# Feed-forward of a decoder layer: the second Hadamard transform as plain float32 products from two alternating buffers

### Which function is being tuned?

```python
def hbitlinear(x, w, bits):
    xh = fwht(x)                    # Walsh-Hadamard transform, divided by sqrt(n)
    xq = act_quant(xh, bits)        # per token, absmax, 8 bits
    wq = weight_quant(w)            # ternary, one scale
    return jnp.einsum('bsh,oh->bso', xq, wq)
...
h = hbitlinear(hidden_states, w_up, ACT_BITS)      # 512 -> 1024
h = jnp.square(jax.nn.relu(h))
out = hbitlinear(h, w_down, ACT_BITS)              # 1024 -> 512
```

### What does the change do?

The split of `v` is left out. `v` exists twice, and windows use the two buffers in turn (`v[n % 2]`); the writer of a buffer waits for the products of the window two before. W multiplies `v` in float32 by the float32 matrix, which the loader's buffer `h_raw` holds and which now stays allocated; the first transform keeps the float32r matrix. Step S is gone on ScalarE, VectorE and GpSimd. The hardware loop is gone too: all windows are written out.

```diff
-        h_raw = sb("h_raw", [P, KD * D])
+        h_raw = F["h_raw"]
...
-        sq, sums, v = (sb(n, [P, M, 512]) for n in ("sq", "sums", "v"))
-        u = [sb("u_" + n, [P, M, 512], F32R) for n in ("hi", "lo")]
+        sq, sums = (sb(n, [P, M, 512]) for n in ("sq", "sums"))
+        v = [sb(f"v{i}", [P, M, 512]) for i in range(2)]
...
+        h_full = F["h_raw"][:, :].rearrange("p (k n) -> p k n", k=KD)
...
-            with eng.Fori(2, GROUPS - 3) as n:
-                window(n, True, True, True, True, True)
-            for n in range(GROUPS - 3, GROUPS + 1):
+            for n in range(2, GROUPS + 1):
                 edge(n)
...
             def U(n, half):
                 if half == 0:
                     if not is_at(n, 0):
-                        pool.wait_ge(v_done[0], n)
+                        for half in range(2):
+                            pool.wait_ge(v_done[half], n)
...
-                pool.tensor_tensor(v[:, 2:4], sums[:, 0:2], sums[:, 2:4], ALU.subtract).then_inc(v_done[1], 1)
-
-            def S(n):
-                pool.wait_ge(u_hi, 2 * n + 2)
-                alone(pool, lone["pool"])
-                pool.tensor_tensor(u[1][:, 2:4], v[:, 2:4], u[0][:, 2:4].bitcast(F32),
-                                   ALU.subtract).then_inc(u_ready[1], 1)
...
+                if n >= 2:
+                    pool.wait_ge(w_done, 2 * GT * (n - 1))
+                    alone(pool, lone["pool"])
+                pool.tensor_tensor(v[n % 2][:, 2:4], sums[:, 0:2], sums[:, 2:4], ALU.subtract).then_inc(v_done[1], 1)
...
-            def S(n):
-                if not is_at(n, 0):
-                    act.wait_ge(w_done, 2 * GT * n)
-                for half in range(2):
-                    act.wait_ge(v_done[half], n + 1)
-                    act.activation(u[0][:, 2 * half:2 * half + 2], v[:, 2 * half:2 * half + 2],
-                                   ACT.Copy).then_inc(u_hi, 1)
...
-                dve.tensor_tensor(v[:, 0:2], sums[:, 0:2], sums[:, 2:4], ALU.add).then_inc(v_done[0], 1)
-
-            def S(n):
-                dve.wait_ge(u_hi, 2 * n + 1)
-                dve.tensor_tensor(u[1][:, 0:2], v[:, 0:2], u[0][:, 0:2].bitcast(F32),
-                                  ALU.subtract).then_inc(u_ready[0], 1)
+                if n >= 2:
+                    dve.wait_ge(w_done, 2 * GT * (n - 1))
+                dve.tensor_tensor(v[n % 2][:, 0:2], sums[:, 0:2], sums[:, 2:4], ALU.add).then_inc(v_done[0], 1)
...
             def W(s, i, n):
                 for half in range(2):
-                    pe.wait_ge(u_ready[half], n + 1)
+                    pe.wait_ge(v_done[half], n + 1)
...
                 for m in range(M):
                     for k in range(2):
-                        for part in range(2):
-                            at = k * 256 + i * P
-                            mm = pe.matmul(w_ps[m // 2][:, m % 2 * 256:(m % 2 + 1) * 256],
-                                           u[part][:, m, at:at + P], h3[:, k, 0:256],
-                                           start=(k == 0 and part == 0), stop=(k == 1 and part == 1))
+                        at = k * 256 + i * P
+                        mm = pe.matmul(w_ps[m // 2][:, m % 2 * 256:(m % 2 + 1) * 256],
+                                       v[n % 2][:, m, at:at + P], h_full[:, k, 0:256], start=(k == 0), stop=(k == 1))
```

More of the change, by code:

```diff
@@ L1741, in feed_forward @@
         v_done = [sem(f"v_done{i}") for i in range(2)]
-        u_ready = [sem(f"u_ready{i}") for i in range(2)]
-        u_hi, w_done = sem("u_hi"), sem("w_done")
+        w_done = sem("w_done")
         small = sem("small")
@@ L1759, in tile_of_X, with over_windows @@
             return X[:, bass.ds(s, 1), :].rearrange("p a n -> p (a n)")
-        def over_windows(eng, T, H1, H2, Q, U, V, S, W, R1, R2, D1, D2):
+        def over_windows(eng, T, H1, H2, Q, U, V, W, R1, R2, D1, D2):
             def window(n, down, second, up, first, after):
@@ L1806, in window @@
                     Q(a + 1, 1)
-                if up:
-                    S(n + 1)
                 if second:
@@ L1857, in V @@
                 alone(pool, lone["pool"])
-                pool.tensor_tensor(v[:, 2:4], sums[:, 0:2], sums[:, 2:4], ALU.subtract).then_inc(v_done[1], 1)
-            def S(n):
-                pool.wait_ge(u_hi, 2 * n + 2)
-                alone(pool, lone["pool"])
-                pool.tensor_tensor(u[1][:, 2:4], v[:, 2:4], u[0][:, 2:4].bitcast(F32),
-                                   ALU.subtract).then_inc(u_ready[1], 1)
-            over_windows(pool, nothing, nothing, nothing, nothing, U, V, S, nothing, nothing, nothing,
+                if n >= 2:
+                    pool.wait_ge(w_done, 2 * GT * (n - 1))
+                    alone(pool, lone["pool"])
+                pool.tensor_tensor(v[n % 2][:, 2:4], sums[:, 0:2], sums[:, 2:4], ALU.subtract).then_inc(v_done[1], 1)
+            over_windows(pool, nothing, nothing, nothing, nothing, U, V, nothing, nothing, nothing,
                          nothing, nothing)
@@ L1927, in D1 @@
                 act.activation(q2T[:, :, :], r3(turn2_ps[:, :], P), ACT.Copy).then_inc(q2_copied, 1)
-            over_windows(act, T, nothing, H2, Q, U, nothing, S, nothing, nothing, R2, D1, nothing)
+            over_windows(act, T, nothing, H2, Q, U, nothing, nothing, nothing, R2, D1, nothing)
         @block.vector
@@ L2013, in D2 @@
                                          op0=ALU.mult, op1=ALU.add).then_inc(result_ready, 1)
-            over_windows(dve, T, H1, H2, nothing, nothing, V, S, nothing, R1, R2, nothing, D2)
+            over_windows(dve, T, H1, H2, nothing, nothing, V, nothing, R1, R2, nothing, D2)
         @block.tensor
@@ L2086, in D2 @@
                 mm.then_inc(down_done, 1)
-            over_windows(pe, T, H1, nothing, Q, U, nothing, nothing, W, nothing, nothing, D1, D2)
+            over_windows(pe, T, H1, nothing, Q, U, nothing, W, nothing, nothing, D1, D2)
 def decoder_layer(nc, d, out):
@@ L2154, in decoder_layer @@
                  "shift": sb("shift", [P, TILES]), "magic": sb("magic", [P, 1]),
-                 "scale_w": sb("scale_w", [P, 2]), "h": sb("h", [P, KD * D], F32R),
+                 "scale_w": sb("scale_w", [P, 2]), "h": sb("h", [P, KD * D], F32R), "h_raw": sb("h_raw", [P, KD * D]),
                  "t": [sb("up_t", [P, D * FF // P], BF16), sb("down_t", [P, D * FF // P], BF16)]}
```

### Where does the old version spend its time?

How to read it: one execution, slowest core, us unless ns; L and a number is a source line. 1 busy time by engine, 2 the same in 40 slices (tenths; PEclk the granted TensorE clock), 3 DMA queues, 4 the chain that set the end, 5 groups by cost and what they waited for, 6 DMA issues and landing times. The chain is left out here.

```text
span 2146.4 us, 34006 instructions
## 1 busy us (share of the span) xinstructions
PE 1954.3 (91%) x11470; PEld 1645.5 (77%) x11470; DVE 1424.7 (66%) x3420; ACT 1006.0 (47%) x2390; POOL 571.2 (27%) x510
## 2 busy tenths in 40 slices
PE   4999999999999999979995699999999999936886
PEld 3999999999999999858884477777777777724664
DVE  6566666666666666566654567676667676664885
ACT  3454545454545454453333344444444444454763
POOL 0232323232323232200000133333333333202432
PEclk9999999999999999879997699999999999977998
DMA  4101010101010101034421200000000000020000
GB/s 178 50 21 50 20 49 20 49 20 49 20 49 20 49 20 59 20 128 158 149 89 41 81 23 20 2 20 22 2 20 2 22 20 0 1 98 1 21 25 35
DMA packets 33412, 92.25 MB, mean 43 GB/s; under 512 B 3024, under 2 KB 4688, under 8 KB 31568
## 3 DMA queue, kind: packets, MB, share of 16 engines
q1 hardware_dynamic: 33360, 91.58, 11.8%
HBM read 66.41 MB, written 25.17 MB: 43 GB/s over the span
## 5 line engine op out<-in xcount | busy, mean ns | idle before, releaser
L1307 POOL TENSOR_TENSOR head_raw<-head_raw,x_rr 128x512 f32<-128x512 f32 x128 | 133.4, 1042 | 307.5 <-DVE x_rr L1390 307.5
L1340 ACT ACTIVATE head_raw<-head_raw,x_nb 128x256 f32<-128x256 f32 x256 | 128.5, 503 | 96.1 <-DVE x_nb L1410 96.1
L48 PE MATMUL a_bank<-a_wv_hi,xT_hi 128*128 128x256 f32 x512 | 144.5, 282 | 0.0
L49 PE MATMUL a_bank<-a_wv_lo,xT_hi 128*128 128x256 f32 x512 | 142.8, 279 | 0.0
L50 PE MATMUL a_bank<-a_wv_hi,xT_lo 128*128 128x256 f32 x512 | 142.7, 279 | 0.0
L365 POOL TENSOR_TENSOR a_prob<-a_prob,a_rr 128x512 f32<-128x512 f32 x64 | 67.3, 1073 | 259.1 <-DVE a_rr L573 259.1
L1405 DVE CUSTOM_DVE_ANT_0 head_raw<-x_s,t_mask 128x256 f32<-128x256 f32 x256 | 98.5, 422 | 51.2 <-PE x_s L50 44.7
L452 ACT ACTIVATE a_e<-a_bank 128x256 f32<-128x256 f32 x128 | 49.2, 384 | 176.3 <-PE a_bank L50 173.1
L472 ACT ACTIVATE a_prob<-a_prob,a_nb 128x128 f32<-128x128 f32 x256 | 99.3, 391 | 68.9 <-DVE a_nb L566 68.9
L535 DVE TENSOR_TENSOR a_kT_lo<-a_bank,a_kT_hi 128x512 fp32r<-128x512 f32 x64 | 44.3, 692 | 128.9 <-ACT a_kT_hi L454 128.9
L454 ACT ACTIVATE a_v_hi<-a_bank 128x512 fp32r<-128x512 f32 x64 | 38.3, 598 | 174.1 <-PE a_bank L50 174.1
(11 more groups left out here) (327 smaller groups left out, 6710.0 us busy)
## 6 DMA issues: line engine op xcount, KB each, us to landing
attT<-a_att SPq DMA_DIRECT2D x32, 512.0 KB, 2.6
head_raw<-attT SPq DMA_DIRECT2D x16, 1024.0 KB, 6.8
head_raw<-in_xw SPq DMA_DIRECT2D x8, 1024.0 KB, 4.8
X<-in_x SPq DMA_DIRECT2D x4, 1024.0 KB, 8.5
raw_q<-in_wq SPq DMA_DIRECT2D x8, 512.0 KB, 3.7
raw_k<-in_wk SPq DMA_DIRECT2D x8, 512.0 KB, 4.5
raw_v<-in_wv SPq DMA_DIRECT2D x8, 512.0 KB, 5.4
X<-in_wo SPq DMA_DIRECT2D x1, 4096.0 KB, 13.6
```

What stands on the lines that cost most here:

```text
L48: pe.matmul(out, lh, rh, start=first, stop=False)
L49: pe.matmul(out, lh, rl, start=False, stop=False)
L1307: pool.tensor_tensor(prob[:, t], prob[:, t], rr[:, t, :].unsqueeze(2).to_broadcast([P, 2, KEYS]), ALU.mult).then_inc(p_ready, 1)
L1340: ins = act.activation(prob[:, t, h, :], prob[:, t, h, :], ACT.Exp, bias=nb[:, t, h:h + 1], scale=X_SCALE, accum_out=rs[:, t, h:h + 1])
```

### How fast was the old version?

| | |
|---|---|
| Time of three runs | 2145.93, 2147.67, 2147.75 us; median 2147.67 |
| Span of the profiled execution, first to last instruction | 2146.4 us |
| TensorE busy | 1954.3 us, 91% |
| VectorE busy | 1424.7 us, 66% |
| ScalarE busy | 1006.0 us, 47% |
| GpSimd busy | 571.2 us, 27% |
| Mean granted TensorE clock, share of full speed | 0.959 |
| From 1910 to 2147 us: TensorE, VectorE, ScalarE, GpSimd busy | 161.28, 156.87, 143.17, 69.01 us of 237 |

### What was predicted before the run?

TensorE was taken to become the bound of the steady period. Some 4 to 5 us over five steady windows and about 5 us in fill and drain made roughly +10 us: 2157 us, range 2147 to 2171.

### Did it help?

The kernel needs nearly the same time, 0.37% more.

The changed kernel takes 2155.14 us (median of five runs, 2153.3 to 2156.04) against 2147.64 us for the kernel before: a ratio of 1.0037, 95% interval 1.0026 to 1.0047. It is 7.5 us slower.

A forecast was written before the change was run, and what follows sets the result against it.

The forecast's parts named there:

- The price of a product: Second transform's products: a plain 256-column product costs about 0.43 us against 0.24, a tile 3.4 us against 1.92.
- The steady period: Steady windows: a period of about 21.7 us, +0.9, some 4 to 5 us over five windows.
- The sum: Steady period: TensorE needs 17.57 + 3.0 = 20.6 us of 20.83 us, so it becomes the bound.
- what the relief is worth: Steady windows: without VectorE's 2.17 us subtraction and two ScalarE copies of 1.05 us, part of TensorE's 3.3 us idle vanishes.
- Fill and drain: Products in the chain: four or five tiles by 1.5 us, less 1 to 2 us for copies gone, about 5 us.
- a faster case: Whole kernel: near 2141 us if VectorE's relief closes nearly every TensorE gap and the drain keeps full clock; faster 0.09.

### Why was the prediction right?

**The main cause.** The second transform's products cost TensorE 1.5 us more per tile, and two tiles make a window. With plain products put into the kernel before and its split kept, it took 2153.55 us, 1.0032 times the kernel before (95% interval 1.0020 to 1.0043), where the changed kernel has 1.0037 (1.0026 to 1.0047). The changed kernel with the old load of TensorE took 2148.44 us, 1.0009 (0.9999 to 1.0018): without the dear products the loss is gone, with the two buffers of v, their waits and the written-out loop all in place. With the loop alone written out the ratio was 0.9999 (0.9989 to 1.0008).

**The price of a product: right.** From four plain records of 512 columns in another stage, 0.43 us was worked out for a 256-column product against 0.24 us for a split pair, 3.4 us per tile against 1.92. In the trace the 16 records of a tile last 3.62 to 3.67 us from first start to last end; with 16 float32r records in their place they last 2.15 us. The difference is 1.5 us. The Trainium skill, page FP8 and Floating Point Precision, section TensorE Precision Notes, says that true float32 makes four passes through the array; the trace is near that if a float32r product is one pass, which no run here shows: 0.43 us for a plain product of 256 columns against 0.12 us for one in float32r, 3.6 times.

**The steady period: right in kind, too small.** Forecast were a period of 21.7 us per window against 20.83, and 4 to 5 us more over five windows; measured were 22.18 us and 6.2 us. The sum took 17.57 + 3.0 us of TensorE's work and left about 1.1 us of idle; its busy time grew by 2.5 us and 2.1 us of idle stayed. The first tile's 1.5 us were nearly covered: the distance from its products to the second tile's grew by 0.4 us, the rest of the period by 1.0.

**The step that failed: what the relief is worth.** It was argued that VectorE's subtraction and ScalarE's copies delay the short steps that TensorE waits for, so that without them part of its idle vanishes. TensorE's idle did not hang on them. The subtraction was priced at 2.17 us, the mean of two kinds: 1.2 us alone, and 3.1 us in the steady windows, where it met GpSimd's. So VectorE was freed of more than was priced, and it still gained nothing:

- With the split left out and TensorE's load as it was, the period stayed at 20.73 us, against 20.8, though VectorE's work fell from 18.7 to 15.6 us. TensorE's four waits stayed at 3.3 us; VectorE's freed time became its own waits.
- The wait for the first tile's result to be read out (1.0 us) was closed by the products. It was gone with plain products and the split kept; with the split left out and cheap products it was 1.1 us. The read-out ended 7.1 us (7.06 to 7.15) after the tile's first product in all these kernels, however long its products took, for VectorE takes the maximum of that result only after the next window's butterflies. A longer tile fills time in which TensorE stood idle.
- The wait that stayed, for xq, the first transform's quantized result, grew from 1.1 to 1.3 us. In VectorE's fixed order the maximum of the first transform stands behind the two clips that make q2, the second transform's quantized result, and those wait 3.5 us for transposes out of the one q2 buffer. With two q2 buffers this wait of TensorE is zero, the period 20.79 us and the kernel 2148.05 us, 1.0007 (0.9997 to 1.0017). So TensorE's 20 us of work would fit in the old period; it is the products together with this chain that cost the time.

**A cost that was not seen: the relief made two engines collide.** Without the split's copies on ScalarE the squares come earlier that GpSimd's sums wait for. GpSimd's sum then starts 0.41 us before VectorE's second clip of q2, and the clip takes 1.37 us instead of 0.43. Where the clip began first, by 0.20 us in the kernel with plain products and the split kept, it took 0.43 us and the sum 1.34 instead of 1.27. Holding GpSimd back until the clip is done took the period from 22.18 to 21.6 us and the kernel to 2151.5 us, 1.0020 (1.0010 to 1.0030), with nothing else moved. The Trainium skill, page SBUF — State Buffer, section SBUF: two separate sides, describes a port pair that VectorE, for some of its instructions, and GpSimd share, held for a whole instruction by the one that starts first while the other blocks; the trace agrees, for the slow clip ends 0.29 us after the end of the sum that it met. The slow subtraction of the kernel before ends 1.08 us after GpSimd's, in both cases 0.14 us less than the instruction takes alone. How far the same overlap occurs in other executions of the kernel with plain products and the split kept is open: its profiled execution, in which the clip began first, was the fastest of seven, 2.2 us under its median.

**Fill and drain: too dear.** About 5 us were forecast for products that lie in the chain there; 0.9 us came. In the first window and in window 6, the first of the drain, the first tile's products do not lie in it: the second tile's products start 7.7 and 7.3 us after them with either kind of product, for the read-out sets that. The forecast also named a faster case, in which denser work holds the full clock through the drain, and that held in part: the drain's granted clock was 0.77 of full before and 0.88 after. Before (the stretch, its length, the busy times of TensorE, its weight loads, VectorE, ScalarE and GpSimd, then granted clock, DMA share and GB/s),

```profile
2101.39:2146.40 45.01, 27.29 (x140) 17.24 (x137) 23.39 (x54) 12.58 (x15) 6.15 (x2) 0.77 0.09 35
...
2108.72:2112.17 3.45, 3.45 (x17) 3.41 (x17) 2.70 (x6) 0.00 (x0) 0.00 (x0) 0.52 0.22 81
```

the second tile of window 6 waited 3.4 us, and then its cheap products ran at half clock and took 3.5 us. After, TensorE worked 1.5 us longer on the tile ahead, waited 1.9 us, and the dear products ran at full clock in 3.7 us:

```profile
2115.05:2118.58 3.53, 3.53 (x17) 3.02 (x18) 2.67 (x6) 0.00 (x0) 0.00 (x0) 1.00 0.21 79
```

In the first window the same tile's wait fell from 3.3 to 1.7 us and its granted clock rose from 0.55 to 1.00. In the last window the first tile's longer products did delay the second's, by 1.7 us, but the last down products ran at full clock in 1.9 us instead of at half clock in 3.55. The longer products thus filled idle time and kept the clock, and cost there nearly nothing; with the cheap products and no split the drain's clock was 0.77 as before (44.98 us).

That the total came so near the forecast of 2157 us is partly luck, because the two sizes were off in opposite ways: 1 to 2 us too little in the steady part, 4 us too much at the ends.

### What carries over to other kernels?

Work taken off an engine is worth nothing until its queue shows that the wait which ends last hangs on that work; here 3 us less on VectorE mostly laid bare a wait for a single buffer that the work had covered. Work added to an engine with gaps is worth its length less the gaps that it covers, and which gaps stay is read from the chain behind each, not from the busy share. When an engine is relieved, look at what it and its neighbours now do at the same moment: a step may run earlier into another engine's way. A mean duration can hide such a meeting: the subtraction's 2.17 us was 1.2 alone and 3.1 beside GpSimd's.

### What did the runs show of the hardware that was not expected?

- VectorE's clip of 128x1024 bf16 in place took 427 ns alone and 1373 ns when it began 0.41 us after a GpSimd sum of 128x512 float32. The clip before it, from float32 to bf16, took 693 to 695 ns throughout the changed kernel, where none began during GpSimd's work; in the drain of the kernel before, one that began during GpSimd's subtraction took 2.08 us. Where the in-place clip and the sum began within 0.01 us of each other, as in the steady windows before, the sum was the slower one: 1.55 us instead of 1.27.
- After a longer stretch of TensorE work and a shorter gap the clock stayed full: the same tile's products took 3.5 us as 16 float32r records at half clock, after a gap of 3.4 us, and 3.7 us as 16 plain float32 records at full clock, after a gap of 1.9 us. Which of the two, the stretch or the gap, decided was not parted.
